# Decoder layer with routed experts: expert slots shared by both token halves, results sent to token order in the loop

## The edit

Both halves use one set of 39 slot tiles. Half 0 fills whole tiles first (at least 9), its remainder shares tiles with half 1; the index arithmetic on VectorE grows from 17 to some 26 small operations in each half. Each slot row carries a 129th number, the row of the result in a buffer in token order (2 rows for each token). In the loop VectorE takes these numbers as indices, and GpSimd scatters each tile's results to the token rows; the indexed gathers behind the loop go, and SyncE loads each batch's results with one plain transfer. All four shared batches run ahead of the loop, their relus on ScalarE. The norms of the first 12 tiles ahead of the cross attention move from VectorE, in the last attention unit but one, to ScalarE, in the last unit.

```diff
@@ -17,11 +17,11 @@
 
 def slot_tiles(tokens, experts):
 
-    return (2 * tokens + experts * (P - 1)) // P
+    return (2 * tokens + experts * P - 1) // P
 
...
         xs = sb("xs", [P, NT, D])
-        xn = sb("xn", [P, NT, D])
+        W = D + 1
+        xrow = sb("xrow", [P, NT, W])
+        xn = xrow[:, :, 0:D]
         xnT = sb("xnT", [P, NT * P])
...
@@ -234,7 +234,10 @@
             return ps[:, OUT_BANK if i < len(FIRST_USES) and i % 2 else MISC_BANK, :]
 
         HT = NT // 2
-        ST = slot_tiles(HT * P, E)
+        ST = slot_tiles(NT * P, E)
+        FULL = -(-(2 * HT * P - E * (P - 1)) // P)
+        HALF = 2 * HT + E
+        YR = 8
         EW = HC * P
 
...
@@ -376,23 +385,28 @@
 
             def load_slots(n):
 
-                hf, t = divmod(n, ST)
-                if t == 0:
-                    sp.wait_ge(s[f"scattered{hf}"], 32 * HT)
+                if n in (0, FULL):
+                    sp.wait_ge(s["scattered0" if n == 0 else "scattered1"], 16 * HT)
                 if n >= 4:
 
                     sp.wait_ge(s["slot_xT_full"], n - 3)
-                sp.dma_start(xg[:, n % 4, :], xslot[hf][t * P:(t + 1) * P, :]).then_inc(s[f"slot_x_in{n % 4}"], 16)
-
-            for m in range(2 * ST + 7):
-                if m < 2 * ST:
-                    load_slots(m)
-                n = m - 7
-                if n >= 0:
-
-                    hf, t = divmod(n, ST)
-                    sp.wait_ge(s["slot_y_ready"], n + 1)
-                    sp.dma_start(yslot[hf][t * P:(t + 1) * P, :], ystage[:, n % 4, :]).then_inc(s[f"slot_y_out{n % 4}"], 16)
+                    sp.wait_ge(s["slot_rows_ready"], n - 3)
+                sp.dma_start(xg[:, n % 4, :], xslot[n * P:(n + 1) * P, :]).then_inc(s[f"slot_x_in{n % 4}"], 16)
+
+            def load_tokens(hf, tiles):
+
+                for i in range(YR):
+                    sp.wait_ge(s[f"slot_y_out{i}"], 16 * len(range(i, tiles, YR)))
+                for b in (2 * hf, 2 * hf + 1):
+                    sp.dma_start(gathered_y[:, hf, b % 2 * TB:(b % 2 + 1) * TB, :, :].rearrange("p j c d -> p j (c d)"),
+                                 ytok[2 * b * L:2 * (b + 1) * L, :].rearrange("(j p c) d -> p j (c d)", p=P, c=2)
+                                 ).then_inc(s[f"tokens_in{b}"], 16)
+
+            for n in range(ST):
+                load_slots(n)
+                if n == HALF + 7:
+                    load_tokens(0, HALF)
+            load_tokens(1, ST)
             for b in range(B):
                 sp.wait_ge(s["combined"], TB * (b + 1))
...
@@ -413,10 +427,10 @@
             nc.gpsimd.affine_select(out=ident[:, :], in_=ident[:, :], compare_op=ALU.not_equal, fill=1.0, base=0,
                                     pattern=[[-1, P]], channel_multiplier=1).then_inc(s["consts"], 1)
             pool.wait_ge(s["consts"], 1)
-            chain(nc.gpsimd.memset(probf[:, 0:ST * D], 0.0))
-            for hf in range(2):
-                pool.dma_start(xslot[hf].rearrange("(p r) d -> p (r d)", p=P), probf[:, 0:ST * D]
-                               ).then_inc(s["slots_zeroed"], 16)
+            chain(nc.gpsimd.memset(probf[:, 0:ST * W], 0.0))
+            chain(nc.gpsimd.iota(probf[:, 0:ST * W].rearrange("p (r d) -> p r d", d=W)[:, :, D], pattern=[[1, ST]],
+                                 base=2 * NT * P, channel_multiplier=ST, allow_small_or_imprecise_dtypes=True))
+            pool.dma_start(xslot.rearrange("(p r) d -> p (r d)", p=P), probf[:, 0:ST * W]).then_inc(s["slots_zeroed"], 16)
             chain(nc.gpsimd.memset(identb[:, :], 0.0))
             nc.gpsimd.affine_select(out=identb[:, :], in_=identb[:, :], compare_op=ALU.not_equal, fill=1.0, base=0,
...
@@ -487,12 +501,24 @@
                     if t in (3, 4, 5, 6):
                         add_up(u, t - 1)
 
-            def scatter(hf, n):
-
-                j, c = divmod(n, 2)
+            def scatter(hf, c, j, done):
+
                 nc.gpsimd.indirect_dma_start(
-                    out=xslot[hf], out_offset=bass.IndirectOffsetOnAxis(ap=posi[:, hf, c, j:j + 1], axis=0),
-                    in_=xn[:, hf * HT + j, :], in_offset=None).then_inc(s[f"scattered{hf}"], 16)
+                    out=xslot[:, :], out_offset=bass.IndirectOffsetOnAxis(ap=posi[:, hf, c, j:j + 1], axis=0),
+                    in_=xrow[:, hf * HT + j, :], in_offset=None).then_inc(s[done], 16)
+
+            def scatter_half(hf):
+
+                pool.wait_ge(s["places_ready"], hf + 1)
+                for j in range(HT):
+                    scatter(hf, 0, j, f"sent{2 * j // HT}")
+                for part in range(2):
+                    lo, hi = part * HT // 2, (part + 1) * HT // 2
+                    pool.wait_ge(s[f"sent{part}"], 16 * (HT // 2) * (hf + 1))
+                    ids = xrow[:, hf * HT + lo:hf * HT + hi, D:W]
+                    chain(nc.gpsimd.tensor_scalar(ids, ids, 1.0, None, ALU.add))
+                    for j in range(lo, hi):
+                        scatter(hf, 1, j, f"scattered{hf}")
 
             pool.wait_ge(s["cross_w_in"], 96)
             for k in range(NT):
@@ -503,24 +529,15 @@
 
                 pool.wait_ge(s["x2n_ready"], k + 1)
                 nc.gpsimd.tensor_tensor(xs[:, k, :], xs[:, k, :], c_bo[:, :], ALU.add).then_inc(s["residual_biased"], 1)
-            pool.wait_ge(s["slots_zeroed"], 32)
-            pool.wait_ge(s["slots_ready"], 1)
-            for n in range(2 * HT):
-                scatter(0, n)
-            pool.wait_ge(s["slots_ready"], 2)
-            for n in range(2 * HT):
-                scatter(1, n)
-
+            pool.wait_ge(s["slots_zeroed"], 16)
             for hf in range(2):
-                last = ST * (hf + 1)
-                for i in range(4):
-                    pool.wait_ge(s[f"slot_y_out{i}"], 16 * len(range(i, last, 4)))
-                for j in range(HT):
-                    for c in range(2):
-                        nc.gpsimd.indirect_dma_start(
-                            out=gathered_y[:, hf, j, c, :], out_offset=None, in_=yslot[hf],
-                            in_offset=bass.IndirectOffsetOnAxis(ap=posi[:, hf, c, j:j + 1], axis=0)
-                        ).then_inc(s[f"gathered{hf * HT + j}"], 16)
+                scatter_half(hf)
+
+            for n in range(ST):
+                pool.wait_ge(s["slot_y_ready"], n + 1)
+                nc.gpsimd.indirect_dma_start(
+                    out=ytok[:, :], out_offset=bass.IndirectOffsetOnAxis(ap=y_row[:, n % YR, :], axis=0),
+                    in_=ystage[:, n % YR, :], in_offset=None).then_inc(s[f"slot_y_out{n % YR}"], 16)
 
         @block.scalar
...
@@ -617,6 +634,11 @@
                         misc(use)
                     if u == NU - 3 and t == 5:
                         root(2)
+                    if u == NU - 1 and 1 <= t <= (NT - TB) // 2:
+                        act.wait_ge(s["x2_shift_ready"], 1)
+                        for m in (2 * t - 2, 2 * t - 1):
+                            nc.scalar.activation(xn[:, m, :], xs[:, m, :], ACT.Identity, bias=shift[:, m:m + 1],
+                                                 scale=rstd[:, m:m + 1]).then_inc(s["x2n_ready"], 1)
             yev(NU - 1)
 
...
@@ -681,10 +703,11 @@
             route_evacuate(3)
             route_exp(1)
             shared(0)
-            shared_relu(1)
-            shared(1)
-            for n in range(2 * ST + 2):
-                if n < 2 * ST:
+            for b in range(1, B):
+                shared_relu(b)
+                shared(b)
+            for n in range(ST + 2):
+                if n < ST:
                     act.wait_ge(s["slot_xT_full"], n + 1)
                     if n >= 2:
...
@@ -860,12 +881,15 @@
                             variance(2)
                     if u == NU - 3 and t == 6:
                         inverse(2)
-                    if u == NU - 2 and t < (NT - TB) // 2:
-                        for m in (2 * t, 2 * t + 1):
-                            norm(m).then_inc(s["x2n_ready"], 1)
+                        nc.vector.scalar_tensor_tensor(shift[:, 0:NT - TB], mv[:, 0:NT - TB, 0], -1.0, rstd[:, 0:NT - TB], ALU.mult, ALU.mult
+                                                       ).then_inc(s["x2_shift_ready"], 1)
             misc(("den", NU - 1))
...
@@ -905,35 +929,85 @@
                 for c in range(2):
                     chain(nc.vector.tensor_tensor(share[:, hf, c, :], share[:, hf, c, :], posf[:, 1, :], ALU.mult))
 
-            def route_slots(hf):
+            def place(hf, base, wrap_from, wrap_by):
 
                 oh1, oh2, tmp, tmp2 = (route_tmp[:, i, :, :] for i in range(1, 5))
-
-                dve.wait_ge(s["counts_ready"], hf + 1)
-                pre = ps[:, LOGIT_BANK[hf], hf * P:hf * P + HT * E]
-                cnt = ps[:, LOGIT_BANK[hf], hf * P + HT * E:hf * P + (HT + 1) * E]
-                tiles, first, through = (tstat[:, i, :] for i in range(3))
```

(203 more changed lines are left out.)

17 lines of the change are left out of this document (5 added, 12 removed), and 4 rows, old and new, of the table s.

## What the kernel has to compute

```python
x = x + attn(layernorm(x), ...)
x = x + xattn(layernorm(x), ctx_768, ...)
x = x + ffn(layernorm(x), ...)
# ffn
logits = x_flat @ W_router
probs = sigmoid(logits)
topk_probs, topk_idx = top_k(probs, 2)
topk_probs = topk_probs / (sum(topk_probs, -1, keepdims=True) + 1e-06)
combine = zeros((N, E)).at[arange(N)[:, None], topk_idx].add(topk_probs)
out = sq_relu(x_flat @ W_sh_up) @ W_sh_down
for e in range(E):
    out = out + combine[:, e:e+1] * (sq_relu(x_flat @ W_up[e]) @ W_down[e])
```

## Baseline

| | |
|---|---|
| time, median of 3 runs | 505.0 us (504.22 to 510.61) |
| the profiled execution: own time, span | 505.04 us, 503.3 us |
| TensorE busy | 443.0 us (88%) |
| VectorE busy | 339.5 us (67%) |
| ScalarE busy | 219.5 us (44%) |
| GpSimd busy | 251.0 us (50%) |
| counts of half 1 on TensorE end (timeline) | 378.2 us |
| shared expert, batch 1, up and down projection on TensorE (timeline) | 3.60 us and 3.84 us |
| its relu copies and its squares on ScalarE (timeline) | 4 x 0.60 us and 2.17 us |
| TensorE busy, 490 to 503 us | 0.00 us |

### One profiled run, no edit

How to read it: one execution, slowest core, us unless ns; L and a number is a source line. 1 busy time by engine, 2 the same in 40 slices (tenths; PEclk the granted TensorE clock), 3 DMA queues, 4 the chain that set the end, 5 groups by cost and what they waited for, 6 DMA issues and landing times.

```text
span 503.3 us, 10821 instructions
## 1 busy us (share of the span) xinstructions
PE 443.0 (88%) x3647; PEld 336.5 (67%) x3662; DVE 339.5 (67%) x910; ACT 219.5 (44%) x424; POOL 251.0 (50%) x355
## 2 busy tenths in 40 slices
PE   5957979998999999999989987987787999999980
PEld 4444446655766566667647576867566999999760
DVE  6555647775876658776972569997627667677752
ACT  1423446562555545554822326563533444444330
POOL 8400637773677617775760614643474700371074
PEclk9975989999999999999995999999989999999996
DMA  8442232222033212222002580000012322342222
GB/s 302 174 96 48 52 76 66 67 64 65 23 76 71 60 33 65 66 66 90 3 7 70 162 345 1 0 2 1 26 53 76 119 77 69 85 127 78 67 59 78
DMA packets 36673, 38.57 MB, mean 77 GB/s; under 512 B 6444, under 2 KB 28236, under 8 KB 36108
## 3 DMA queue, kind: packets, MB, share of 16 engines
q1 hardware_dynamic: 34284, 30.67, 22.3%
q0 software_dynamic: 2336, 7.21, 4.2%
HBM read 14.57 MB, written 10.44 MB: 50 GB/s over the span
## 4 chain that ended last, share of the span: by engine, by line
PE 65%; DVE 16%; SPq 5%; issue 5%; DMA 3%; POOL 3%; ACT 3%; DVEq 0%; POOLq 0%; ACTq 0%
PE ps L1214 9%; PE ps L1192 9%; PE ps L1411 7%; PE ps L1400 7%; PE ps L1229 7%; SPq L324 5%; PE ps L1169 3%; PE ps L1156 3%; PE ps L1143 3%; POOL probT L520 3%; PE ps L1164 2%; PE ps L1118 2%; DVE cstat L956 2%; DVE cstat L984 2%; DVE xn L738 2%
## 5 line engine op out<-in xcount | busy, mean ns | idle before, releaser
L605 ACT ACTIVATE probT<-ps 128x1024 f32<-128x1024 f32 (+3 forms) x128 | 88.2, 703 | 80.4 <-PE ps L1214 80.1
L484 POOL TENSOR_SCALAR_AFFINE_SELECT probT<-probT 128x256 f32<-128x256 f32 x128 | 51.9, 408 | 118.8 <-ACT probT L605 118.3
L768 DVE CUSTOM_DVE_ANT_0 ps<-ps,c_V 128x384 f32<-128x384 f32 (+1 forms) x128 | 78.0, 642 | 16.4 <-PE ps L1192 16.3
L1214 PE MATMUL ps<-big,lstack 98*128 98x512 f32 (+3 forms) x256 | 75.4, 386 | 7.2 <-DMA big<-mT 3.5
L1192 PE MATMUL ps<-lstack,big 96*128 96x128 f32 (+3 forms) x256 | 73.3, 386 | 2.1 <-ACT wB L547 2.1
L1214 PEld LDWEIGHTS ps<-big,lstack 98*128 98x128 f32 x256 | 43.3, 197 | 35.9 <-issue 29.4
L520 POOL DMA_INDIRECT probT<-y_slots,posi x32 | 30.9, 965 | 63.9 <-DMA y_slots<-ystage 54.8
L478 POOL TENSOR_TENSOR early<-probT 128x768 f32<-128x768 f32 x32 | 58.3, 1822 | 0.0
L1192 PEld LDWEIGHTS ps<-lstack,big 96*128 96x128 f32 x256 | 47.4, 204 | 6.8 <-DVE negm L768 4.4
L1400 PE MATMUL ps<-xslotT,f_upE 128*128 128x128 f32 x368 | 49.1, 276 | 2.4 <-DVE f_upE L1033 2.0
L771 DVE TENSOR_REDUCE negm<-ps 128x2 f32<-128x512 f32 (+1 forms) x48 | 31.6, 686 | 25.2 <-PE ps L1195 16.9
(11 more groups left out here) (169 smaller groups left out, 773.8 us busy)
## 6 DMA issues: line engine op xcount, KB each, us to landing
big<-qhi SPq DMA_DIRECT2D x128, 64.0 KB, 2.0
big<-qlo SPq DMA_DIRECT2D x64, 64.0 KB, 2.0
x_slots<-probT POOLq DMA_DIRECT2D x2, 1472.0 KB, 9.2
xg<-x_slots SPq DMA_DIRECT2D x46, 64.0 KB, 2.0
y_slots<-ystage SPq DMA_DIRECT2D x46, 64.0 KB, 1.5
f_up<-in_wup SPq DMA_DIRECT2D x1, 2304.0 KB, 8.5
f_dn<-in_wdown SPq DMA_DIRECT2D x1, 2304.0 KB, 13.7
value_scratch<-c_V SPq DMA_DIRECT2D x8, 154.0 KB
```

Source lines behind the costliest of these rows:

```text
L484: nc.gpsimd.affine_select(out=probT[:, n % PIECES, :, 0:P], in_=probT[:, n % PIECES, :, 0:P], compare_op=ALU.is_ge, fill=0.0, base=0, patt ...
L605: nc.scalar.activation(probT[:, n % PIECES, :, 0:w], ps[:, 2 + 2 * (n % 2):4 + 2 * (n % 2), 0:w], ACT.Exp).then_inc(s["probs_ready"], 1)
L768: nc.vector.tensor_tensor_reduce(sc, sc, mask_add[:, L - w:L], -1.0, -2.0 * NEG, ALU.add, ALU.min, neg_max[:, u % 2, heads[0], j:j + 1]).t ...
L1214: last = nc.tensor.matmul(ps[:, bank, 0:w], lstack[:, b * L + i * P:b * L + (i + 1) * P], qstack[b % 2][:, h, i * P:L], start=True, stop=True)
```

## A guess before measuring

TensorE was taken to pace the experts' loop, with GpSimd's 16 indexed gathers holding the end behind it. Sum: 505.0 - 13.3 + 12 - 12 + 3.5 - 3.5 + 1.5 = 493.2 us; predicted 493 us, 484 to 502.

## Timing with the edit

Change in run time: -3.9%.

The kernel after takes 487.28 us (median; 486.95 to 491.64). Beside it the kernel before has a median of 507.64 us (504.22 to 510.61), since its executions lie near 505 us at a mean granted clock of 0.947 or near 510 us at 0.934, and the trace shown ahead is one of the former. The ratio is 0.9605 (95% interval 0.9545 to 0.9665). The profiled execution after took 487.08 us, with a span of 485.3 us; what follows compares it with the span of 503.3 us before, 18.0 us longer, while the medians differ by 20.4 us.

What follows compares the result with a forecast made beforehand.

Steps and rivals of the forecast that it cites:

- Seven tiles fewer: In the experts' loop, where TensorE sets 1.90 us a tile: seven of 46 tiles go, 7 x 1.90 = -13.3 us.
- The loop slower by VectorE's index copy: In the experts' loop: VectorE's added copy of about 0.2 us slows the pace to about 1.99 us, +3.5 us over 39 tiles.
- The loop starting later: Ahead of the loop: two more shared batches on TensorE's path, partly covering index arithmetic and the second half's scatter, +12 us.
- The tail: From the last down projection to the end: about 28 us becomes about 16 us with scatter, loads, adds and store, -12 us.
- The norms leaving VectorE: In VectorE's chain near 252 us: the norms leave it, ScalarE having room in the last unit, about -3.5 us.
- The longer index arithmetic in the cross stage: In the cross attention: half 0's longer index arithmetic holds up its last tiles, +1.5 us.
- The strongest way to a slower end: In the loop: index copies wait for late loads and GpSimd's scatters, 2.4 us a tile, 19.5 us back, about 513 us.

## Review

### Why the forecast came near while several of its terms were off

The forecast was 493 us, by a sum of -11.8 us from 505.0 us; the kernel took 487.28 us, and the two profiled spans differ by 18.0 us. The main causes of the measured gain are three: seven slot tiles fewer (with seven empty ones added the new kernel takes 500.5 instead of 487.28 us, +13.2), plain loads in token order instead of 16 indexed gathers behind the loop (with the gathers back it takes 498.18 us, +10.9), and the norms' new place (with them back it takes 494.22 us, +6.9). Against them stand a later start of the loop and a longer cross stage, together +13.3 us in the traces; 31.0 less 13.3 us is 17.7 us, near the 18.0 us measured.

That the sum came within 6 us is in part luck. Three terms were priced too unfavourably by some 3 us each (the loop's pace, its later start, the norms) and one too lightly by 2.8 us (the cross stage), and no term reckoned with TensorE's clock, which had a share in the last three of these four.

- **Seven tiles fewer, forecast -13.3 us: right.** From the loop's first up projection to its last it is 85.6 us before and 73.2 after, and seven empty tiles lengthened that stretch by 12.9 us and the span by 13.3 us.

- **The loop slower by VectorE's index copy, forecast +3.5 us: wrong, it was about +0.9 us over the whole loop.** The forecast let the copy of a tile's indices slow each tile by some 0.09 us. But in mid loop a tile still takes 1.90 us, as two up projections show (423.57 and 425.47 us). Before, the copy of a result began 0.81 us behind the relu, since it waited for TensorE; after, 0.70 us behind it (428.49 and 429.19 us). The index copy of 0.14 us starts before that copy has ended (429.40 and 429.48 us), so that from the result's copy to the next weights' copy it is 0.84 instead of 0.73 us: the 0.11 us added are the 0.11 us gained. Only the last three steps, in which VectorE also has half 0's weighted adds, take 2.36, 2.71 and 2.35 us; such steps took 2.26 us before.

- **The loop starting later, forecast +12 us: the sense right, the size 9.0 us.** TensorE works without a gap from 370 to 380 us, and the matmuls that count half 1's tokens for each expert come 1.9 us sooner after the first shared up projection, since the second up projection now fills the time in which the first waits for ScalarE's squares. Of the 9.0 us, 1.8 us are the first shared up projection itself, which took 5.46 us, at a granted clock of 0.50 to 0.53 until 360 us, instead of 3.67 us. The one other order that was tried didn't save the cost: with these two batches behind the loop again, the loop started 7.5 us sooner, waited for the second half's scatter, and the run took 488.92 us.

- **The tail, forecast -12 us: right.** From the last up projection to the end it fell from 32.3 to 19.9 us, and with the gathers back, all else as after, it was 32.1 us. The gathers were the tail; the shared batches were hidden behind them.

- **The norms leaving VectorE, forecast -3.5 us: mis-sized, it was -6.5 to -7 us.** The forecast counted VectorE's time and took TensorE's clock as given. VectorE's lateness in the last attention unit but one, where the norms had stood, cost only 1.4 us. But before, and with the norms put back, TensorE then ran at half its clock for some 14 us, which cost 6.2 us more. With the norms on VectorE in the last unit the time was 487.37 us, so the unit mattered, not the engine. In the crowded unit a norm waited for GpSimd. The timeline of the kernel before:

```profile
251.28 0.50 DVE L738 TENSOR_SCALAR xn<-xs,mv,rstd 128x128 f32<-128x128 f32 x2
...
252.09 2.27 DVE L738 TENSOR_SCALAR xn<-xs,mv,rstd 128x128 f32<-128x128 f32 x2
252.10 1.81 POOL L478 TENSOR_TENSOR early<-probT 128x768 f32<-128x768 f32 x1
```

A pair of norms takes 0.50 us alone and 2.27 us beside an addition on GpSimd, which starts 0.01 us behind it; the pair ends 0.45 us after the addition does. The Trainium skill says in "SBUF — State Buffer", section "SBUF: two separate sides", that VectorE and GpSimd share a pair of ports, and that for a VectorE instruction in a two-port mode or with two inputs in SBUF, whichever of the two engines starts first holds the pair for its whole instruction while the other blocks; these rows fit that, though they don't show in which mode the norms ran. The waiting alone didn't decide the time: with the norms on VectorE in the last unit, three pairs took 1.27 to 1.72 us beside such additions.

Why the clock fell isn't shown. Before, TensorE was busy for 8.44 us of 252 to 262 us, and in the kernel after for 9.34 us, so idle time there looks like the cause. But in the run that differs from the kernel after only in the place of two shared batches, much later, it was busy for the same 9.34 us and the granted clock fell to 0.50 all the same, with the same 6.2 us lost. So how much of these 6.2 us the new place saves can vary from one execution to the next.

The Trainium skill says in "TensorE: Matmul & The Clock Gate", section "What's actually happening", that a gate passes half or all of the clock's pulses by how busy the array has lately been; the traces agree in that the granted clock stands at 0.50 or 1.00 in these stretches.

- **The longer index arithmetic in the cross stage, forecast +1.5 us: mis-sized, the stage grew by 4.3 us.** The arithmetic ahead of the last cross additions grew from 4.1 us (352.08 to 356.20) to 6.0 us (346.82 to 352.86), which is 1.9 us and near the forecast. The rest was left out. The last cross output behind the arithmetic took 2.48 us instead of 1.35, at a granted clock of 0.50 from 354 to 358 us where it was 0.87 and 1.00 before: 1.1 us. And the arithmetic began 1.3 us later after the first cross transpose (65.2 instead of 63.9 us), with a granted clock of 0.91 from 320 to 340 us and 0.83 from 340 to 350 us, where it was 1.00 before. In the run with two shared batches behind the loop the clock stayed at 1.00 there, and it began after 63.9 us as before. Why the clock fell in this stage stays open: a run with fill matmuls in the gaps at its end kept the clock up at first, lost it later, and took 485.8 us, too near to 487.28 us to decide.

The strongest way to a slower end, a loop at 2.4 us a tile because of index copies that wait, didn't come: only the last tiles took that long, and there half 0's weighted adds (0.34 and 0.35 us) stood on VectorE too.

### What to carry to other kernels

A late engine can cost less by its lateness than TensorE loses by its clock behind it: read the granted clock behind a crowded stretch, and try the work in a stretch with room before you move it to another engine. Indexed transfers on GpSimd were best spread over a loop that TensorE paces, with plain transfers alone behind it. A copy of 0.14 us on an engine that is nearly full cost nothing in mid loop, since it filled a wait of about the same size.

### What the runs showed of the hardware that was not expected

- Some 14 us at a granted clock of 0.50 cost TensorE 6.2 us, where VectorE's lateness had cost 1.4 us.
- The fall isn't fixed by the instructions: in the run with the norms on ScalarE and two shared batches behind the loop, TensorE was as busy ahead of it as in the kernel after (9.34 us of 10), and the clock was 0.50 from 264 to 272 us as well.
- Indexed scatters on GpSimd at one a tile, each 0.98 us, left the loop's pace at 1.90 us a tile.
